# Gated linear attention: the decay exponential made on ScalarE in a buffer of its own, with reordered edges

**Trace summary.** The page is one execution under the profiler, slowest core; times in us unless marked ns, Lnnn a source line. Parts: engine busy times, 40 slices in busy tenths (PEclk is TensorE's granted clock), DMA queues, the critical chain, the costliest instruction groups (busy, mean ns, idle before and its releaser), DMA issues.

```text
span 1844.0 us, 29973 instructions
## 1 busy us (share of the span) xinstructions
PE 1797.1 (97%) x8389; PEld 1476.6 (80%) x8389; DVE 1432.0 (78%) x2675; ACT 1250.0 (68%) x2425; POOL 1363.7 (74%) x1071
## 2 busy tenths in 40 slices
PE   7898999999999999999899999999999999999997
PEld 5677888888888888888788888888888888888874
DVE  4566888778787878778688888877787888777886
ACT  4655777677676767676576677677776777667664
POOL 3235878878787878787688978778787877778775
PEclk9989999999999999999999999999999999999999
DMA  8223222232322322222444313222231323222223
GB/s 261 103 81 98 63 81 77 62 81 79 81 79 62 86 54 100 56 86 80 137 133 129 122 55 89 80 75 70 72 90 47 91 68 91 68 78 70 73 87 114
DMA packets 88767, 161.68 MB, mean 88 GB/s; under 512 B 9616, under 2 KB 10976, under 8 KB 88704
## 3 DMA queue, kind: packets, MB, share of 16 engines
q1 hardware_dynamic: 87984, 159.16, 29.1%
q0 software_dynamic: 720, 1.77, 0.3%
HBM read 147.78 MB, written 13.11 MB: 87 GB/s over the span
## 4 chain that ended last, share of the span: by engine, by line
PE 92%; DVE 3%; issue 1%; ACT 1%; DMA 1%; POOL 1%; SPq 0%; DVEq 0%; ACTq 0%
PE pO L542 20%; PE pG L542 19%; PE pQ L542 19%; PE pK L542 10%; PE pY L542 10%; PE pS L542 5%; PE pC L542 5%; PE pZ L542 4%; DMA raw<-wstream 1%; PE pK L614 1%; PE pK L601 1%; DVE wl L1181 0%; DVE small L1398 0%; DVE xl L1181 0%; ACT sg L864 0%
## 5 line engine op out<-in xcount | busy, mean ns | idle before, releaser
L542 PE MATMUL pO<-wh,yq 128*128 128x512 f32 (+1 forms) x1029 | 347.3, 398 | 3.7 <-DVE sinT L1292 3.0
L1616 POOL TENSOR_TENSOR wl<-raw,wh 128x512 fp32r<-128x512 f32 x214 | 286.0, 1356 | 8.4 <-ACT wh L864 8.4
L1193 DVE SCALAR_TENSOR_TENSOR pS<-pS,scal,gb 128x128 f32<-128x128 f32 x512 | 145.1, 352 | 188.6 <-PE pS L542 144.9
L1601 POOL TENSOR_TENSOR yw<-yw,s 128x512 f32<-128x512 f32 x128 | 165.6, 1294 | 166.5 <-ACT yw L864 165.9
L1606 POOL TENSOR_TENSOR yq<-yw,yq 128x512 fp32r<-128x512 f32 x127 | 194.2, 1529 | 103.4 <-ACT yq L864 100.1
L542 PEld LDWEIGHTS pO<-wh,yq 128*128 128x128 f32 (+1 forms) x1029 | 194.7, 189 | 51.1 <-issue 5.3
L542 PE MATMUL pG<-xh,wh 128*128 128x512 f32 (+1 forms) x516 | 213.3, 413 | 0.0
L1587 POOL TENSOR_TENSOR q<-tq,tr 128x512 f32<-128x512 f32 x128 | 172.5, 1348 | 51.2 <-DVE tr L1235 51.1
L542 PE MATMUL pG<-xh,wl 128*128 128x512 f32 (+1 forms) x516 | 203.5, 394 | 0.0
L542 PE MATMUL pO<-wl,yq 128*128 128x512 f32 x512 | 203.1, 397 | 0.0
L1597 POOL TENSOR_TENSOR qe<-q,gb 128x512 f32<-128x512 f32 x128 | 198.5, 1551 | 4.6
(11 more groups left out here) (263 smaller groups left out, 4632.2 us busy)
## 6 DMA issues: line engine op xcount, KB each, us to landing
raw<-wstream SPq DMA_DIRECT2D x224, 256.0 KB, 5.3
gb<-decay_rows SPq DMA_DIRECT2D x128, 256.0 KB, 3.9
gb<-decay_exps SPq DMA_DIRECT2D x128, 256.0 KB, 4.9
acc<-x SPq DMA_DIRECT2D x16, 256.0 KB, 8.2
fg<-gate_layer SPq DMA_DIRECT2D x13, 256.0 KB, 5.2
fx<-x SPq DMA_DIRECT2D x13, 256.0 KB, 6.1
out<-fg SPq DMA_DIRECT2D x13, 256.0 KB, 2.0
x_hi<-xh SPq DMA_DIRECT2D x2, 1024.0 KB, 5.1
```

The source lines that it names most:

```text
L542: return nc.tensor.matmul(o, l, r, start=start, stop=stop)
L1193: last = stt(out=pS[:, c], in0=pS[:, c], scalar=scal_v[:, DT, s, h:h + 1], in1=dec[:, c], op0=ALU.mult, op1=ALU.mult)
L1601: tt(heads(yw[:, :]), heads(yw[:, :]), chunk_of(s_v, s), ALU.mult).then_inc(g_t, 1)
L1616: tt(slab(wl, k), part(raw, slot), slab(wh, k).bitcast(F32), ALU.subtract).then_inc(w_lo_done, 1)
```

**Starting point.**

| | before |
|---|---|
| median time | 1843.67 us |
| the profiled execution: its time, its span | 1846.22 us, 1844.0 us |
| TensorE busy | 1797.1 us (97%) |
| VectorE, ScalarE, GpSimd busy | 1432.0, 1250.0, 1363.7 us (78%, 68%, 74%) |
| mean ScalarE copy of a 128x512 score tile | 598 ns |
| decay row loads, exponential row loads | 128 and 128, 256 KB each |

**Task.**

```python
xn = layernorm(x)                                  # x: 2 batches x 1024 tokens x 512
q, k, v = rope(xn @ Wq.T), rope(xn @ Wk.T), xn @ Wv.T   # 32 query heads, 8 key heads, D = 128
dt = softplus(xn @ Win.T + dt_bias); g = dt * -exp(A_log_bias)
G = cumsum(g) in each chunk of 128 tokens
decay = where(causal, exp(G[i] - G[j]), 0)
y_intra = ((q @ k.T) * decay) @ (v * dt)
state = state * exp(G[-1]) + (k * exp(G[-1] - G)).T @ (v * dt)
y_inter = (q * exp(G)) @ state_of_the_chunk_before
y = rmsnorm(y_intra + y_inter) * gnorm_w * silu(xn @ Wg.T)
s = y @ Wo.T
g = silu(xn @ kernel + bias + lora_of_each_block(xn) + shared_lora(xn))
out = x + s * g
```

**Patch.** The table of exponentials in DRAM and its loads go; ScalarE computes `eg = exp(row)` once a step, after the root mean square of the chunk before and ahead of the copy of the scores, and GpSimd masks from the row buffer into a single buffer `dec`. The row buffers are now free once the exponential and the mask have read them; the mask waits for the decayed scores of the chunk before, the exponential for the query product before. Besides: the prologue computes statistics and normalisation one round earlier; the reload of the tokens is issued after the step's weight loads; the first step projects the next keys ahead of its chunk state; the last four final tiles have their own buffers, and the last output projection has its own bank and operand buffers, with the product and the sum prepared for it taken apart.

```diff
             def decay_rows(c, T, row):
-                if c > 1:
-                    sp.wait_ge(v_sf, after(T + c - 2))
-                    sp.wait_ge(g_qe, after(T + c - 2))
-                sp.dma_start(decay_row(c), cum_rows[bass.ds(row, 1), :].to_broadcast([P, R * C])
-                             ).then_inc(gb_in[c % 2], 16)
-                sp.dma_start(exp_row(c), exp_rows[bass.ds(row, 1), :].to_broadcast([P, R * C])
-                             ).then_inc(gb_in[c % 2], 16)
+                if c > 0:
+                    sp.wait_ge(a_eg, after(T + c - 2))
+                    sp.wait_ge(g_mask, after(T + c - 2))
+                sp.dma_start(gb[:, (c % 2) * 512:(c % 2 + 1) * 512],
+                             cum_rows[bass.ds(row, 1), :].to_broadcast([P, R * C])).then_inc(gb_in[c % 2], 16)
...
-                    if end and j + 1 < BATCH and s % CU == 0:
-                        sp.wait_ge(pe_g, after(T + s + CU - 1)); sp.wait_ge(pe_kp, after(G * 2 + s // CU))
-                        sp.wait_ge(pe_vp, after(G * 2 + s // CU))
-                        x_unit_back(s // CU)
-                    if last and s > CU:
-                        if s == CU + 1:
-                            for c_ in range(CH - 3, CH):
-                                tile_back(j, c_)
-                            tile_back(j, CU)
+                    if last and s == CU:
+                        for c_ in range(CU, CH):
+                            tile_back(j, c_)
...
                         slab_load(N + m, SLOT[m], BACK[m], wstream[bass.ds(src, P), :])
+                    if end and j + 1 < BATCH and s % CU == 0:
+                        sp.wait_ge(pe_g, after(T + s + CU - 1)); sp.wait_ge(pe_kp, after(G * 2 + s // CU))
+                        sp.wait_ge(pe_vp, after(G * 2 + s // CU))
+                        x_unit_back(s // CU)
...
                     # TensorE, output(T + CH - 1) of the last chunk
-                    output(T + CH - 1, None)
+                    output(T + CH - 1, None, pQ, (vsh, vsl))
...
+                    if late:
+                        keys(un, usb, weights(KEYS))
                     if s < KEPT:
                         chunk_state(K + s, s, u)
                     sum_squares(t)
-                    if ahead and h == 0:
+                    if ahead and h == 0 and not late:
                         keys(un, usb, weights(KEYS))
...
+            def exp_cum(c, par, T):
+                act.wait_ge(gb_in[par % 2], 8 * T + 16 * (par // 2 + 1))
+                act.wait_ge(g_qe, after(c - 1))
+                f(eg[:, :], gb[:, (par % 2) * 512:(par % 2 + 1) * 512], ACT.Exp).then_inc(a_eg, 1)
...
                     if not (first and s == 0):
                         rms(t - 1)
+                    if nxt:
+                        exp_cum(t + 1, s + 1, T)
...
+            def last_y_hi(t):
+                act.wait_ge(v_yg, after(t)); act.wait_ge(pe_cs, after(ALL_STEPS // CH * KEPT - 1))
+                f(vsh[:, :], yw[:, :], ACT.Copy).then_inc(a_yh, 1)
...
                 coming = [n for n in (2 * r + 4, 2 * r + 5) if n < TILES]
-                if r > 1:
-                    for n in coming:
-                        statistics(n)
-                    for n in coming:
-                        normalise(n)
+                following = [n + 2 for n in coming if n + 2 < TILES]
+                for n in following:
+                    statistics(n)
+                for n in following:
+                    normalise(n)
...
             def mask(c, par, T):
-                pool.wait_ge(gb_in[par % 2], 16 * T + 32 * (par // 2 + 1))
+                pool.wait_ge(gb_in[par % 2], 8 * T + 16 * (par // 2 + 1))
+                pool.wait_ge(v_sf, after(c - 1))
...
             def q_decayed(c, s):
-                pool.wait_ge(pe_y, after(c - 1))
+                pool.wait_ge(a_eg, after(c)); pool.wait_ge(pe_y, after(c - 1))
```

More of the change, by code:

```diff
@@ L92, in build @@
         cum_dram = nc.dram_tensor("decay_rows", (BATCH * 2 * P, C), F32, kind="Internal").ap()
-        exp_dram = nc.dram_tensor("decay_exps", (BATCH * 2 * P, C), F32, kind="Internal").ap()
         xh_dram = nc.dram_tensor("x_hi", (BATCH * P, KT * UNIT), F32, kind="Internal").ap()
@@ L98, in build @@
         cum_rows = cum_dram.rearrange("(r h) t -> r (h t)", h=R)
-        exp_rows = exp_dram.rearrange("(r h) t -> r (h t)", h=R)
         xh = sb("xh", KT * SEQ, F32R)
@@ L119, in build @@
         st32 = sb("st32", R * D)
-        gb = sb("gb", 4 * 512)
+        gb = sb("gb", 2 * 512)
+        dec = sb("dec", 512)
+        eg = sb("eg", 512)
         qe = sb("qe", 512)
@@ L181, in chunk @@
             return t[s // CU][:, (s % CU) * C:(s % CU + 1) * C]
[L183 to L189, removed]
         def heads(t):
@@ L206, in build @@
         lb = q32[:, 0:NT * 512].rearrange("p (t o) -> p t o", t=NT)
-        mix = [t[:, :].rearrange("p (t m) -> p t m", t=NT) for t in (part(gb, 2), qe)]
+        mix = [t[:, :].rearrange("p (t m) -> p t m", t=NT) for t in (eg, qe)]
         bsh = [kr[i * RANK:(i + 1) * RANK, :] for i in range(2 * BATCH)]
@@ L238, in build @@
         x_back = [sem(f"x_back{i}") for i in range(2)]
-        fin_in = [sem(f"fin_in{i}") for i in range(5)]
+        fin_in = [sem(f"fin_in{i}") for i in range(6)]
         cum_out = sem("cum_out")
         gl_out = [sem(f"gl_out{i}") for i in range(2)]
-        out_out = [sem(f"out_out{i}") for i in range(5)]
+        out_out = [sem(f"out_out{i}") for i in range(6)]
         pe_names = ("scores", "qproj", "oproj", "y", "kproj", "vproj", "cstate", "sumsq", "ktrans", "vtrans",
@@ L247, in build @@
             sem("pe_" + n) for n in pe_names]
-        act_names = ("w_hi", "decay", "ysq", "ysq_hi", "vT", "v32", "kn", "ln_ss", "rms", "y_hi",
+        act_names = ("w_hi", "expg", "decay", "ysq", "ysq_hi", "vT", "v32", "kn", "ln_ss", "rms", "y_hi",
                      "exp_gate", "ln_gate", "sigm", "vs_hi", "s_hi", "q_hi", "kT_hi", "v_copy")
-        (a_wh, a_dec, a_y2, a_y2h, a_vT, a_v, a_kn, a_ln, a_r, a_yh, a_e, a_u, a_sg, a_vsh, a_dh, a_qh, a_kTh, a_vc) = act_sems = [
+        (a_wh, a_eg, a_dec, a_y2, a_y2h, a_vT, a_v, a_kn, a_ln, a_r, a_yh, a_e, a_u, a_sg, a_vsh, a_dh, a_qh, a_kTh, a_vc) = act_sems = [
             sem("act_" + n) for n in act_names]
@@ L286, in slot_of @@
             return WO + NEXT.index(k)
-        OWN = TILES - 3
+        OWN = TILES - 4
         LAST_SLAB = KERN + (BATCH * GROUPS - 1) * SLABS + QGKV + 3
-        own = [part(t, i) for t in (cosT, sinT, raw) for i in range(2)]
+        own = [part(t, i) for t in (cosT, sinT) for i in range(2)] + [part(raw, i) for i in range(RING)]
         def fin_slot(k):
@@ L324, in build @@
         GL_OUT = TILES // 2 * 16
-        gl_pre = [gcb, part(gb, 3)]
+        gl_pre = [gcb, dec]
         gl_sig = [sg, yw]
@@ L507, in _ @@
             sp.wait_ge(p0["rows_sb"], 1)
[L508 to L511, removed]
+            sp.dma_start(cum_dram.rearrange("(n p) t -> p n t", p=P), eg[:, :].rearrange("p (n t) -> p n t", t=C)
+                         ).then_inc(cum_out, 16)
+            sp.wait_ge(cum_out, 16)
             sp.sem_inc(passed, 1)
@@ L531, in _ @@
                 sp.sem_inc(passed, 1)
-            for i in range(2, 5):
+            for i in range(2, 6):
                 sp.wait_ge(out_out[i], 16)
@@ L641, in sum_squares, with output @@
                 mm(pZ[:, :], ones_r[:, :], sl[:, :], False, True).then_inc(pe_ss, 1)
-            def output(t, n):
+            def output(t, n, pO=pO, parts=None):
                 pe.wait_ge(a_yh, after(t)); pe.wait_ge(g_yl, after(t))
-                pe.wait_ge(v_acc, after(t - 1))
+                if parts is None:
+                    pe.wait_ge(v_acc, after(t - 1))
+                yh_, yl_ = parts or (yh, yl)
                 for h in range(R):
@@ L651, in output @@
                     w = slice((QGKV + h) * 512, (QGKV + h + 1) * 512)
-                    last = mm3(pO[:, :], yh[:, cols], yl[:, cols], wh[:, w], wl[:, w], h == 0, h == R - 1)
+                    last = mm3(pO[:, :], yh_[:, cols], yl_[:, cols], wh[:, w], wl[:, w], h == 0, h == R - 1)
                     if h == 1:
@@ L879, in w_hi @@
                 w_hi_at(N + m, slot, 16 * (FIRST_USES[slot] + G * PER_GROUP[slot] + nth + 1), k)
+            def exp_cum(c, par, T):
+                act.wait_ge(gb_in[par % 2], 8 * T + 16 * (par // 2 + 1))
+                act.wait_ge(g_qe, after(c - 1))
+                f(eg[:, :], gb[:, (par % 2) * 512:(par % 2 + 1) * 512], ACT.Exp).then_inc(a_eg, 1)
             def decay(c, cc):
                 act.wait_ge(g_mask, after(c))
-                dec = decay_row(cc)
                 for h in range(R):
@@ L1036, in steps @@
                     rms(T + CH - 1)
-                    y_hi(T + CH - 1)
+                    last_y_hi(T + CH - 1)
             def tile_rstd(n):
@@ L1112, in _ @@
                 coming = [n for n in (2 * r + 4, 2 * r + 5) if n < TILES]
-                if r > 1:
```

(41 more changed lines are left out.)

**Effect.** The edit hardly moved the run time (-0.47%).

| | before | changed |
|---|---|---|
| median time | 1843.66 us (1842.11 to 1847.24, 6 runs) | 1835.13 us (1833.97 to 1837.37, 6 runs) |
| ratio to before | | 0.9953, 95% interval 0.9941 to 0.9965 |
| profiled execution: its time, its span | 1846.22, 1844.0 us | 1833.97, 1832.1 us |
| ScalarE busy | 1250.0 us (68%) | 1313.3 us (72%) |
| row loads in the steps | 256 | 128 |

The kernel is faster by 8.5 us. The two profiled executions are 12.2 us apart, since the one of before took 2.6 us more than its median and the one of the changed kernel 1.2 us less.

What follows compares the result with a forecast made beforehand. The prediction took TensorE, busy all 220 us from 180 to 400 us, as the bound where the decay changes act. With 0 for steady steps, 5 + 5 + 3.5 + 2 = 15.5 us less gave 1828 us, range 1819 to 1837.

Steps and rivals of the forecast that it cites:

- the prologue: Before the loop's first chunk: normalising a round ahead removes TensorE's later waits for normalised tiles, 6.7 us, say 5 us gained.
- the turn between the batches: 900 to 1000 us: weight loads issued ahead of the token reload end TensorE's 5.4 us idle, say 5 us gained.
- the end: Last output projection: own bank and operand buffers remove a 3.0 us wait, plus half a us for tail loads; 3.5 us.
- the first step: Before the first chunk state: the key projection fills part of TensorE's 2.5 us of waits, 2 us gained.
- the steady steps: 180 to 400 us: added exponential and removed loads do not move TensorE, as ScalarE often waits for VectorE; 0 us.
- way to a slower kernel: Every step: the waiting exponential delays the score copy, TensorE waits 0.2 us in 128 steps, 26 us more, 1854 us.

Runs made afterwards that it cites:

- the decay part alone: The kernel before with only the decay part changed, the four other changes left out; 1842.52 us, ratio 0.9995 to before.
- the rows released late: The changed kernel, new load order kept, with each row load again waiting for the decayed scores two chunks earlier; 1835.53 us, ratio 0.9953 to before.

**Why the prediction was right in its direction and range, and where its steps missed.**

The prediction was 1828 us with a range of 1819 to 1837 us: 15.5 us less, as 5 in the prologue, 5 at the turn between the batches, 3.5 at the end, 2 in the first step, and nothing in the steady steps. Measured were 1835.13 us, 8.5 us less. The range held, near its upper end; the term for the steady steps missed clearly, and each of the four edge terms came wholly or in part by another way than the one given.

**Main cause of the outcome.** The gain is that of the kernel's edges, less a loss of 0.45 us in each of the 15 head groups that follow another, 6.8 us. At the edges two things came together. TensorE idles less: by 5.2 us in the four chunks of the turn, where its 5.4 us stall is gone, by 2.5 us from the last chunk on, and by 1.0 us in the first four steps. And matmuls that ran at the 1.2 GHz level before now run at the 2.4 GHz level: in the traces TensorE's busy time falls by 4.9 us ahead of chunk 0 (142.4 to 137.5 us for the same 657 matmuls), 2.4 us at the turn (54.5 to 52.1 us), 1.3 us at the end (13.4 to 12.1 us), and by 1.5 us in the first step (10.2 to 8.7 us, with the decay part alone), some 10 us in all. The mean granted clock of the whole kernel was 0.987 to 0.991 in each of the 30 executions of the kernel before whose clock is on record and 0.993 to 0.995 in each of 6 of the changed kernel, so this is not the luck of one trace, though its size in each stretch is read from single ones. The prediction had no term for it. By the medians the edges gave 8.5 + 6.8 = 15.3 us, nearly the 15.5 us predicted; as a good part came by the clock, that agreement is luck.

The decay part by itself is worth nothing that can be told: with it alone the kernel took 1842.52 us against 1843.6 us (ratio 0.9995, 0.9986 to 1.0004). Its gains in the traces, at the turn (7.6 us), ahead of chunk 0 (2.6 us) and in the first step (1.4 us), are in great part paid back in the groups (0.48 us each, 7.2 us), and the two traces lie further apart than the medians. The 7.4 us from there to 1835.13 us belong to the other changes, above all to the new last tile and the new prologue.

**The steady steps: 0 predicted, 6.8 us lost.** The prediction said that the exponential ahead of the score copy would fall into time in which ScalarE waits for VectorE anyway. That is so in most steps, and not in the first of each head group of 8 steps. There ScalarE begins the root mean square later (its first part starts 0.67 us after the first score matmul, 470.26 to 470.93 us; at the fifth step of a group in the kernel before it is 0.20 us, 633.24 to 633.44 us), goes on without a gap through the exponential and the copy of the values, and copies the scores 0.56 us later than before (2.91 us after the first score matmul, not 2.35 us). VectorE makes the low part of the scores and then the gated y, and TensorE waits for the gated y: by the starts of its matmuls this makes 0.43 of the group's 0.45 us. With the exponential moved behind the copies of scores and values, the group went from 105.29 to 104.86 us and the kernel from 1835.13 to 1827.54 us. The prediction had named this delay as its way to a slower kernel, 0.2 us in each of 128 steps; it came once in 8 steps. The Trainium skill states in Perfetto Trace Analysis, section Per-engine timelines, under Tensor Engine Instruction, that ScalarE, VectorE and GpSimd are strict first-in, first-out; the trace agrees: the input of the score copy was ready at 472.28 us, yet the copy of the values, which stands ahead of it and was itself held by the exponential, started first at 472.69 us, and the score copy at 473.17 us.

**The turn: 5 predicted, 7.6 us gained in the traces, for another reason.** Of the 7.6 us, 5.2 us are less idle time, as forecast, and 2.4 us are matmuls behind the stall that no longer run at the lower level of the clock. The prediction gave the end of the stall to the new order of the loads. With the reload of the tokens put back ahead of the weights and all else changed, the kernel still took 1835.65 us and the four chunks of the turn 52.32 us, not 59.94. What helps is that the row buffer is now free once the mask and the exponential have read it, so that SyncE's queue goes on a step earlier. With the old wait for the decayed scores put back and the reload first the four chunks took 57.49 us and the kernel 1839.65 us; with the old wait and the new order, 52.33 us and 1835.53 us. With one row load a step either cure is enough, and the changed kernel has both. The Trainium skill says in DMA: Bandwidth & Descriptors, section Anatomy of one DMA — SWDGE (gpsimd) path, that "DMA engines do not wait on semaphores": any wait is held by the issuing sequencer. The traces agree: with the reload first, putting back the row load's wait alone moved its issue from 886.51 to 893.73 us, and the weight loads behind it from 890.33 to 896.43 us.

**The prologue: 5 predicted, 4.7 us in the traces, 1 to 2 us by experiment, and not as less waiting.** The prediction was that normalising a round ahead takes waits for normalised tiles from TensorE. The two waits inside the loop (6.6 us) did go, but 4.7 us of waits for the low part of the LoRA rows and a few smaller ones took their place: ahead of chunk 0 TensorE idles 22.9 us before and 23.2 us in the changed kernel. The step in which a wait that goes becomes time won failed. Chunk 0 starts 4.66 us earlier because the same 657 matmuls took 4.9 us less, with a granted clock of 0.97 in place of 0.94. With the old order of normalisation in the changed kernel they took 140.2 us, 2.7 us more than in the changed kernel, the idle time was no longer (22.4 us), chunk 0 came 1.9 us later, and the kernel took 1837.37 us, 2.2 us more by the medians of 5 and 6 executions, 1.3 us by their means, with ranges that overlap. Another 2.6 us of the 4.66 came with the decay part alone, and of these too it is the busy time that fell. Why less work falls on the lower level is not shown.

**The end: 3.5 predicted, 3.8 us measured, 1.5 of it by the clock.** The wait of 3.0 us before the last output projection, for VectorE's last but one product, went; one of 0.8 us for the low part of the last y is there now. The projection starts 2.3 us earlier after the mark of the last chunk (11.96 us in place of 14.27), and this is what the bank and operands of its own are worth; where these changes were left out, with the decay part alone, the end took 22.90 us. The other 1.5 us are its 12 matmuls, which took 4.49 us at a granted clock of 0.64 before and 3.03 us at 1.00. That does not come with the new last tile for certain: of six traces that have it, in one, with the rows released late, they started at the same point and took 4.58 us at 0.63, and the end 20.41 us. So the mechanism held, but the size was met by a term that the prediction did not have.

**The first step: 2 predicted, 1.6 us measured, most of it for another reason.** The prediction gave it to the earlier key projection, which was to fill part of a wait of 2.5 us. Over the first four steps TensorE's idle time falls from 2.5 to 1.6 us, and the projection is worth some 0.5 us (chunks 0 to 4 in 49.68 us with it, 50.20 us without). The rest is the clock: with the decay part alone, and the old order of that projection, the first step was as short (11.27 us from chunk 0 to 1, 12.72 before) while TensorE idled 2.5 us in both; its busy time fell from 10.18 to 8.72 us with a granted clock of 1.00 in place of 0.87. A wait of 1.8 us of ScalarE for a weight load ended there too, but TensorE's idle time shows nothing of it.

**What to carry to other kernels.**

Work that is added to an engine with idle time can cost in one place and not in another, as other engines wait for what stands behind it: look at the tightest step of the period, not the mean one, and put it into a gap that ends on a foreign wait (0.6 us of ScalarE per step cost 7.6 us in one place and nothing a few instructions later). In a queue that issues many loads, the wait at the head of a step decides when all the others leave; ask of each buffer what frees it, as an earlier release can do what a new order was meant to do. Add up the stretches between fixed marks of two traces before telling which of several changes did what, and part each into idle and busy time with the granted clock: a wait that is gone at one place and a stretch that is shorter need not be the same thing (22.9 and 23.2 us idle ahead of chunk 0, and 4.66 us between the two starts).

**What was not expected of the hardware.**

During the reload at the turn the loads of the kernel before ran at 352 to 414 GB/s for 8.5 us. Its rate in slices of 0.5 us from 900 us on:

```profile
GB/s 139 123 115 107 229 352 397 410 414 406 406 406 393 393 385 410 369 385 385 401 377 393 283 156 242 180 90 102 111 250 205 213 307 406 410 324 242 131 49 0
```

The 8 weight loads of 256 KB from 895 to 935 us took 2.8 to 11.4 us to land (median 8.2), where the median over the whole kernel before is 5.3 us, and 2.8 us over the changed kernel, which moves 128 MB in place of 162 MB.

The stall there cost more than its own length. TensorE idled 5.4 us, from 913.9 to 919.3 us, and its granted clock was 0.73 from 915 to 920 us and 0.59 from 920 to 925 us, so part of the time at the 1.2 GHz level fell on work behind the stall: up to about 924 us its matmuls of 128x512 start 0.43 us apart, behind that 0.23 us. The four chunks took 7.6 us longer than without it, 5.2 us of them idle and 2.4 us busy. The changed kernel has a clock of 1.00 from 900 to 1000 us.

The same stretch at the lower level can cost 1.5 us or nothing by where it falls. In the changed kernel it lies on the projection ahead of a wait near the end (until about 1823 us), which then waits 0.8 us instead of 2.0; with the rows released late it lies on the last output projection, and the end is 1.6 us longer.
